# Delta layer: where VectorE sums the squared keys and scales the keys within a step

## The chip, the cores and the metric

The program runs on one core of one Trainium2 chip, in float32. Its time is the device time of one execution in microseconds; lower is better. The core's engines are TensorE (PE in the profile; PEld are its weight loads), VectorE (DVE), ScalarE (ACT), GpSimd (POOL) and SyncE (SP, which here only issues DMAs). Each works through its own instructions in the order in which they were written, and they meet at semaphores.

## The reference

Four layers stand one behind the other, each with a layer norm ahead of it and added to its input: a delta network, a mixture of 8 experts, an attention over the heads, and a second mixture of experts. The change is in the first, for x of 4 x 1024 rows of 256:

```
Q, K, V = x@Wq, x@Wk, x@Wv          # 16 heads of 64
beta = sigmoid(x@Wbeta + b_beta)
K = K / max(norm(K), 1e-12)         # per row and head
for each t:                          # W starts at zero, 64 x 64 per head
    err  = v_t - W k_t
    W    = W + beta_t * outer(err, k_t)
    o_t  = W q_t
out = O @ Wout
```

The sum of squared keys is what norm(K) needs, and the scaling of the keys is the division.

## The kernel before

The recurrence over 1024 positions is taken in chunks of C = 64. Two of the four sequences are worked on together, one in the lower and one in the upper 64 partitions, so that the layer has NB = 32 blocks of 128 rows: 16 chunks of one pair of sequences, then 16 of the other. In a block the recurrence is a triangular system of 64 unknowns for each of 32 matrices (16 heads, 2 sequences). The products of the keys among themselves (`gram`) give the system; its 16 x 16 diagonal blocks are inverted by forward substitution, and matmuls put the inverse of the whole together (`cross`, `inverse`, `first`, `second`, `solve`).

**How the blocks go around.** The products G lie with 64 rows in the partitions. VectorE writes G (L587), SyncE writes it to memory (L334) and reads the 128 diagonal blocks back with one block to a partition (L340, tile dl_blk). VectorE then substitutes, rows 1 to 15 of all 128 blocks at once: two instructions a row, a product (L603) and a reduction (L607), each as wide as the row. L613 writes the turned copy; SyncE writes both to memory (L345) and reads them back in the layout of the matmuls (L353, L357); GpSimd spreads them on the diagonal (L402, L408), and TensorE takes up `cross` with the result.

**How the keys come about.** TensorE multiplies x with Wk (L782, tile dl_low). ScalarE squares the result (L484, tile dl_Y, which also holds the first solution Y later in the step). VectorE sums each head's 64 squares and puts a floor under the sum (`sum_squares`, L570 and L572); ScalarE takes the root (`norms`, L489, with a table load ahead of it); VectorE takes the reciprocal and scales the keys (`keys`, L576 and L579, tile dl_K). TensorE then turns them (`turn_keys`, L797), then the next block's normalised rows (`turn_x`, L766, from `normalise`, L553 and L556).

**What sets the order.** Each engine has a list of (stage, lag), which `steps` runs through once a step: in step s a stage works on block s - lag. A list is the order of an engine's instructions in each of its steps; nothing is moved by a scheduler. So in one step VectorE makes the keys of block s (lag 0), substitutes for block s - 1 (lag 1) and solves with block s - 2 (lag 2). TensorE's list is: gram (lag 1), values, cross (2), keys (0), recall, inverse (2), queries (0), first (2), turn_keys (0), turn_x (-1), second, answer_state, solve (2), the router's turn (4), project (3), rates (-1), answer_new (2), the router's logits (4), new_state (2). ScalarE's is: squares (0), keep_rest, keep_inverse (2), norms (0), two deviations, keep_queries (0), keep_first (2, L517), keep_xc (-1), keep_keys (0), and so on. SyncE's is: blocks_out (1), tokens (-2), residual_rows (2), blocks_in (1), store (4), inverses_out, inverses_in (1).

Of the kernel before, what the change touches and what calls it, by code (L numbers as in the profile page):

```python
# [133 lines left out]
def delta_layer(nc, consts, x, Wq, Wk, Wv, Wbeta, b_beta, Wout, emptied, Wr, W1, W2, cap, slots, base_out, hand):  # L134
# [9 lines left out]
    GATE, ROUTE, SEND = 4, 5, 6  # L144
# [3 lines left out]
    with ExitStack() as ctx:  # L148
# [110 lines left out]
        def since(eng, s, n):  # L259

            if n > 0:
                eng.wait_ge(s, n)
# [9 lines left out]
        def steps(order):  # L272

            for s in range(-1, NB + SEND):
                for stage, lag in order:
                    if 0 <= s - lag < NB:
                        stage(s - lag)
# [266 lines left out]
        def _(dve):  # L544
# [50 lines left out]
            def substitute(first, last):  # L595

                def run(b):
                    if first == 1:
                        dve.wait_ge(blk_in, 16 * (b + 1))
                        since(dve, t_out, 16 * b)  # L600
                    for t in range(first, last):
                        since(dve, column, COLUMNS * b + 2 * t - 2)
                        dve.tensor_tensor(part[:, 0:t, 0:t], TB2[:, 0, 0:t, 0:t].rearrange("p s c -> p c s"),  # L603
                                          blk[:, 0:t, t].unsqueeze(1).broadcast_to([P, t, t]), ALU.mult
                                          ).then_inc(column, 1)
                        dve.wait_ge(column, COLUMNS * b + 2 * t - 1)
                        dve.tensor_reduce(TB2[:, 0, t, 0:t], part[:, 0:t, 0:t], AX.X, ALU.add, negate=True  # L607
                                          ).then_inc(column, 1)
                return run
# [132 lines left out]
            for t in range(SUB):  # L742
                dve.memset(TB2[:, 0, t, t:t + 1], 1.0).then_inc(state0, 1)
            dve.wait_ge(state0, 3 + SUB)
            steps([(gram, 1), (causal, 1), (keep_x, 2), (substitute(1, 3), 1), (statistics, -1), (substitute(3, 6), 1),
                   (sum_squares, 0), (substitute(6, 8), 1), (keys, 0), (normalise, -1), (m_inverse_root, GATE),
                   (substitute(8, 11), 1), (add_second, 2), (substitute(11, 14), 1), (scale_u, 2),
                   (substitute(14, SUB), 1), (turn, 1), (choose, ROUTE), (rates_z, -1), (residual, 3), (rates, -1),
                   (m_statistics, 3), (keep_logits, GATE), (new_state, 2), (keep_counts, ROUTE), (assign, ROUTE)])
# [1093 lines left out]
```

## Time and profile before

| | |
|---|---|
| Time, median of 3 runs | 3066.88 us (3065.01 to 3070.02) |
| The profiled execution | 3065.18 us |
| its span | 3063.4 us |
| TensorE busy, share of the span | 94% |
| VectorE busy | 54% |
| ScalarE busy | 38% |
| GpSimd busy | 15% |

The delta layer takes about the first 1,070 us. The layers behind it do not begin before its last rows are routed. A row of a timeline has the start in us, the length in us, engine and line, the operation with the tile written and the tiles read, and in brackets, where the engine stood still before it, for how long and what released it. Where many alike stand together the length is that of the whole group, and x is their number. A tile's name hides which buffer it is: m_rows holds keys and queries for the matmuls in this layer, and dl_U is also the tile of X.

### The profile page before, as it was taken

What the parts mean: (1) busy time and instruction counts of PE and PEld (TensorE: products, weight loads), DVE (VectorE), ACT (ScalarE), POOL (GpSimd) and SP (SyncE); (2) the same over time, 40 slices, a digit from 0 to 9 for tenths busy, and PEclk for the clock granted to TensorE, in tenths of its full rate; (3) what the DMA queues carried; (4) which work ended last, traced back from release to release, by engine and by line L of the source; (5) the groups of instructions that cost most, each with busy time, mean ns of one, the idle gap of its engine ahead of it and who ended that gap; (6) DMA issues with size and microseconds to landing.
All of it is one profiled execution on the core that took longest, in us unless ns stands there. A gap on an engine that the chain in (4) does not pass through costs nothing. (4 is left out here: it accounts for less than half of the span.)

```text
span 3063.4 us, 75789 instructions
## 1 busy us (share of the span) xinstructions
PE 2868.0 (94%) x32180; PEld 1824.6 (60%) x32180; DVE 1668.3 (54%) x3906; ACT 1162.8 (38%) x2019; POOL 467.9 (15%) x331
## 2 busy tenths in 40 slices
PE   5999999999999769996999999999999999999979
PEld 3777777777777547775444455444545445454556
DVE  3666666676767412222666546666466654656531
ACT  2333333333333100012555535555355553555321
POOL 1232333334343221111000000000000100001011
PEclk9999999999999979998999999999999999999979
DMA  6232323223232322204000001000010000000133
GB/s 184 43 63 47 60 48 57 53 49 70 57 68 45 103 98 93 93 15 117 1 1 1 1 1 42 1 8 6 1 42 1 6 1 20 9 1 1 69 97 103
DMA packets 354929, 135.78 MB, mean 44 GB/s; under 512 B 284491, under 2 KB 342710, under 8 KB 354594
## 3 DMA queue, kind: packets, MB, share of 16 engines
q1 hardware_dynamic: 335714, 98.85, 14.4%
q10 hardware_dynamic: 13120, 20.97, 2.1%
q0 software_dynamic: 5760, 11.12, 1.1%
q8 instruction: 256, 4.19, 0.6%
q14 instruction: 79, 0.64, 0.1%
HBM read 79.58 MB, written 55.28 MB: 44 GB/s over the span
## 5 line engine op out<-in xcount | busy, mean ns | idle before, releaser
L1340 ACT ACTIVATE at_E<-at_ring,at_ntop 128x1024 f32<-128x1024 f32 x512 | 570.4, 1114 | 723.2 <-DVE at_ntop L1439 723.0
L1439 DVE TENSOR_REDUCE at_ntop<-at_ring 128x1 f32<-128x1024 f32 x512 | 603.2, 1220 | 246.4 <-PE at_ring L1720 246.4
L1720 PE MATMUL at_ring<-m_rows,at_K 64*128 64x512 f32 x2048 | 510.2, 616 | 3.0 <-ACT at_E L1340 2.6
L1757 PE MATMUL at_mix<-at_E,at_Vs 128*64 128x512 f32 x2048 | 495.9, 605 | 0.0
L1720 PEld LDWEIGHTS at_ring<-m_rows,at_K 64*128 64x128 f32 x2048 | 176.6, 186 | 330.9 <-issue 167.3
L1676 PEld LDWEIGHTS at_ring<-m_w,m_w 128*128 128x128 f32 x1016 | 174.4, 191 | 203.9 <-issue 189.7
L1676 PE MATMUL at_ring<-m_w,m_w 128*128 128x256 f32 x1016 | 288.6, 408 | 0.6 <-ACT m_w L1322 0.6
L1757 PEld LDWEIGHTS at_mix<-at_E,at_Vs 128*64 128x64 f32 x2048 | 124.2, 136 | 181.2 <-issue 156.8
L603 DVE TENSOR_TENSOR dl_part<-dl_TB,dl_blk 128x1 f32<-128x1 f32 (+14 forms) x480 | 146.0, 304 | 150.6 <-DMA dl_blk<-dl_g_blocks 140.6
L1103 PE MATMUL m_bank<-m_w,m_hid 128*128 128x256 f32 (+1 forms) x896 | 198.4, 380 | 0.7 <-DVE m_hid L1043 0.7
L1446 DVE RECIPROCAL at_rsum<-at_esum 128x2 f32<-128x2 f32 x256 | 42.2, 165 | 272.5 <-ACT at_E L1340 268.1
L1103 PEld LDWEIGHTS m_bank<-m_w,m_hid 128*128 128x128 f32 (+1 forms) x896 | 158.1, 178 | 38.0 <-issue 7.1
L1084 PE MATMUL m_bank<-m_rowsT,m_w 128*128 128x320 f32 (+1 forms) x768 | 179.7, 395 | 0.9 <-DVE m_rowsT L1028 0.9
L484 ACT ACTIVATE dl_Y<-dl_low 128x1024 f32<-128x1024 f32 x32 | 32.8, 1024 | 355.6 <-PE dl_low L782 355.6
L1084 PEld LDWEIGHTS m_bank<-m_rowsT,m_w 128*128 128x128 f32 x768 | 136.3, 195 | 42.6 <-DVE m_rowsT L1028 1.6
L392 POOL TENSOR_TENSOR dl_B<-dl_G,m_cst 128x1024 f32<-128x1024 f32 x64 | 149.4, 2354 | 42.3 <-DVE dl_G L587 42.3
L1683 PEld LDWEIGHTS at_ring<-m_w,m_w 128*128 128x128 f32 x1016 | 148.8, 191 | 10.4
L1683 PE MATMUL at_ring<-m_w,m_w 128*128 128x128 f32 x1016 | 153.6, 275 | 0.0
L1298 POOL DMA_INDIRECT slots<-at_row,at_slot_in x32 | 31.4, 981 | 713.6 <-DVE at_slot_in L1544 509.8
L1010 ACT ACTIVATE m_hid<-m_bank 128x320 f32<-128x320 f32 x64 | 28.0, 437 | 289.0 <-PE m_bank L1084 289.0
L1305 POOL TENSOR_TENSOR at_row<-at_row,at_b_o 128x2048 f32<-128x2048 f32 x4 | 18.1, 4534 | 765.5 <-DMA at_row<-x 765.5
L782 PE MATMUL dl_low<-m_w,dl_xc 128*128 128x512 f32 x256 | 124.7, 632 | 4.6 <-DVE dl_PT L592 4.6
(212 smaller groups left out, 3921.8 us busy)
## 6 DMA issues: line engine op xcount, KB each, us to landing
dl_g_blocks<-dl_G SPq DMA_DIRECT2D x64, 256.0 KB, 4.2
m_w<-L_ffn_W ACTq DMA_DIRECT2D x10, 1024.0 KB, 6.4
m_w<-L_ffn_w ACTq DMA_DIRECT2D x10, 1024.0 KB, 6.4
dl_t_blocks<-dl_TB SPq DMA_DIRECT2D x32, 256.0 KB, 2.2
slots<-dl_empty SPq DMA_DIRECT2D x25, 260.0 KB, 9.1
m_w<-L_ffn_W SPq DMA_DIRECT2D x6, 1024.0 KB, 10.5
m_w<-L_ffn_w SPq DMA_DIRECT2D x6, 1024.0 KB, 9.2
m_rows<-slots SPq DMA_DIRECT2D x8, 650.0 KB, 4.2
```

Source lines behind the costliest of these rows:

```text
L392: pool.tensor_tensor(heads(dst[:, b % 2]), heads(G[:]), by_head(cst[:, C_LVL + l * C:C_LVL + (l + 1) * C]), ALU.mult).then_inc(done, 1)
L603: dve.tensor_tensor(part[:, 0:t, 0:t], TB2[:, 0, 0:t, 0:t].rearrange("p s c -> p c s"), blk[:, 0:t, t].unsqueeze(1).broadcast_to([P, t, t] ...
L782: last = pe.matmul(c_ps[:, i], xc[:, b % NXC, k], wk[:, k, i * 512:(i + 1) * 512], start=(k == 0), stop=(k == KD - 1))
L1084: product = pe.matmul(bank[2 + n % 4][:, 0:half], w1[u][:, k, f * P:(f + 1) * P], rowsT[:, k, q * half:(q + 1) * half], start=(k == 0), st ...
L1103: product = pe.matmul(bank[6 + j % 2][0:rp, 0:D], hid[:, f, j * rp:(j + 1) * rp], w2[u][:, f], start=(f == 0 and not biased), stop=(f == F ...
L1340: act.activation(E[:, i], ring[(2 * g + h) % 3][:].rearrange("p i s -> p (i s)"), ACT.Exp, bias=ntop[:, i:i + 1], accum_out=esum[:, i:i + ...
L1439: dve.tensor_reduce(ntop[:, i:i + 1], ring[(2 * g + h) % 3][:].rearrange("p i s -> p (i s)"), AX.X, ALU.max, negate=True).then_inc(ntop_ok, 1)
L1446: dve.reciprocal(rsum[:, i:i + 2], esum[:, i:i + 2]).then_inc(rsum_ok, 1)
L1676: last = pe.matmul(ps, w[:, k, a * P:(a + 1) * P], xT[b % 2][:, k, cols], start=(k == 0), stop=(k == KD - 1))
L1683: last = pe.matmul(ps, xT[b % 2][:, k, t * P:(t + 1) * P], wv[:, k, a * P:(a + 1) * P], start=(k == 0), stop=(k == KD - 1))
L1720: last = pe.matmul(ring[(2 * g + h) % 3][:, q], K[HEAD[h], n % 2, t * P:(t + 1) * P], Q[HEAD[h], n % 2, q * 512:(q + 1) * 512], start=True ...
L1757: last = pe.matmul(mix[HEAD[h], q], Vs[:, i], E[:, i, q * 512:(q + 1) * 512], start=(t == 0), stop=(t == TB - 1))
```

## The change

In VectorE's list `sum_squares` is moved from behind the substitution's rows 3 to 5 to a place ahead of its row 1, and `keys` from behind rows 6 and 7 to a place ahead of them. The stages themselves stay as they are.

```diff
-            steps([(gram, 1), (causal, 1), (keep_x, 2), (substitute(1, 3), 1), (statistics, -1), (substitute(3, 6), 1),
-                   (sum_squares, 0), (substitute(6, 8), 1), (keys, 0), (normalise, -1), (m_inverse_root, GATE),
+            steps([(gram, 1), (causal, 1), (keep_x, 2), (sum_squares, 0), (substitute(1, 3), 1), (statistics, -1), (substitute(3, 6), 1), (keys, 0),
+                   (substitute(6, 8), 1), (normalise, -1), (m_inverse_root, GATE),
```

What it makes of VectorE's instructions in a step in the middle of the layer, ahead of the substitution (L592 and L620 are the last before it, L603 and L607 its first row; + is now, - was before):

```order
 L592 TENSOR_TENSOR dl_PT<-dl_low,m_cst 128x1024
 L620 TENSOR_TENSOR dl_U<-dl_chain,m_cst 128x1024
+L570 TENSOR_REDUCE dl_ss<-dl_Y 128x16
+L572 TENSOR_SCALAR dl_ssc<-dl_ss 128x16
 L603 TENSOR_TENSOR dl_part<-dl_TB,dl_blk 128x1
 L607 TENSOR_REDUCE dl_TB<-dl_part 128x1
```

The sum and its floor stand ahead of the instruction that waits for the diagonal blocks. The same step from the fifth row of the substitution on, where the two stages stood before (dl_ss and dl_ssc are the sum and its floor, dl_K the scaled keys, dl_rstd begins the normalised rows of the next block, L553 and L556):

```order
 L607 TENSOR_REDUCE dl_TB<-dl_part 128x5
-L570 TENSOR_REDUCE dl_ss<-dl_Y 128x16
-L572 TENSOR_SCALAR dl_ssc<-dl_ss 128x16
+L576 RECIPROCAL dl_rkn<-dl_kn 128x16
+L579 TENSOR_TENSOR dl_K<-dl_low,dl_rkn 128x1024
 L603 TENSOR_TENSOR dl_part<-dl_TB,dl_blk 128x6x6
 L607 TENSOR_REDUCE dl_TB<-dl_part 128x6
 L603 TENSOR_TENSOR dl_part<-dl_TB,dl_blk 128x7x7
 L607 TENSOR_REDUCE dl_TB<-dl_part 128x7
-L576 RECIPROCAL dl_rkn<-dl_kn 128x16
-L579 TENSOR_TENSOR dl_K<-dl_low,dl_rkn 128x1024
 L553 RECIPROCAL dl_rstd<-dl_std 128x1
```

The reciprocal and the scaling follow on the fifth row; rows six and seven stand between the keys and the normalised rows. And VectorE's first step of all, in which there is no substitution yet:

```order
 L564 TENSOR_SCALAR dl_ez<-dl_ez 128x16
 L566 RECIPROCAL dl_beta<-dl_ez 128x16
+L570 TENSOR_REDUCE dl_ss<-dl_Y 128x16
+L572 TENSOR_SCALAR dl_ssc<-dl_ss 128x16
 L547 BN_STATS dl_bn<-dl_x_ln 128x6
 L549 BN_AGGR dl_mv<-dl_bn 128x2
-L570 TENSOR_REDUCE dl_ss<-dl_Y 128x16
-L572 TENSOR_SCALAR dl_ssc<-dl_ss 128x16
 L576 RECIPROCAL dl_rkn<-dl_kn 128x16
 L579 TENSOR_TENSOR dl_K<-dl_low,dl_rkn 128x1024
```

There the statistics of the next block's rows (L547, L549) now stand between the sum and the scaled keys. On the other engines and on SyncE's queue nothing is moved.

## Rows read from the trace of the kernel before

**Rows 1.** Waits of TensorE, 0 to 1040 us, then 100 to 1000: total us, times, longest.
```profile
PE dl_low L797 <- DVE dl_K L579: 39.4, 31, 4.2
...
PE dl_low L797 <- DVE dl_K L579: 34.5, 29, 2.0
PE dl_chain L759 <- POOL dl_T L402: 4.7, 8, 1.3
```
**Rows 2.** Timeline of TensorE, in one step.
```profile
412.04 1.16 PE L759 MATMUL dl_chain<-dl_T,dl_B 64*64 64x64 f32 x64 [0.35 <-POOL dl_T L402]
...
422.56 1.16 PE L759 MATMUL dl_chain<-dl_R,dl_TT 64*64 64x64 f32 x64
...
425.04 1.09 PE L797 MATMUL dl_low<-m_cst,dl_K 128*128 128x128 f32 x8 [1.32 <-DVE dl_K L579]
425.96 0.38 PE L766 MATMUL dl_rest<-m_cst,dl_xn 128*128 128x128 f32 x2
426.28 1.16 PE L759 MATMUL dl_chain<-dl_Y,dl_B 64*64 64x64 f32 x64
...
429.12 1.12 PE L759 MATMUL dl_chain<-dl_R,dl_TT 64*64 64x64 f32 x62
```
**Rows 3.** Timeline of VectorE, the same step.
```profile
418.93 0.16 DVE L603 TENSOR_TENSOR dl_part<-dl_TB,dl_blk 128x1 f32<-128x1 f32 x1 [4.44 <-DMA dl_blk<-dl_g_blocks]
...
419.59 0.42 DVE L547 BATCH_NORM_STATS2 dl_bn<-dl_x_ln 128x6 f32<-128x256 f32 x1
...
421.27 1.21 DVE L570 TENSOR_REDUCE dl_ss<-dl_Y 128x16 f32<-128x1024 f32 x1
...
422.60 0.22 DVE L603 TENSOR_TENSOR dl_part<-dl_TB,dl_blk 128x36 f32<-128x36 f32 x1
...
423.48 0.24 DVE L576 RECIPROCAL dl_rkn<-dl_kn 128x16 f32<-128x16 f32 x1
423.75 1.23 DVE L579 TENSOR_TENSOR dl_K<-dl_low,dl_rkn 128x1024 f32<-128x1024 f32 x1
...
425.09 0.41 DVE L556 TENSOR_SCALAR dl_xn<-dl_x_ln,dl_mv,dl_rstd 128x256 f32<-128x256 f32 x1
...
427.50 1.22 DVE L626 TENSOR_TENSOR dl_R<-dl_R,dl_chain 128x1024 f32<-128x1024 f32 x1 [0.20 <-PE dl_chain L759]
...
430.87 1.22 DVE L631 TENSOR_TENSOR dl_U<-dl_chain,dl_beta 128x1024 f32<-128x1024 f32 x1
```
**Rows 4.** Timeline of ScalarE, the same step.
```profile
416.87 1.02 ACT L484 ACTIVATE dl_Y<-dl_low 128x1024 f32<-128x1024 f32 x1 [11.08 <-PE dl_low L782]
...
419.96 1.28 ACT L489 ACT_TABLE_LOAD   x1
...
424.12 1.01 ACT L517 ACTIVATE dl_Y<-dl_chain 128x1024 f32<-128x1024 f32 x1
```
**Rows 5.** Timeline of GpSimd, this step and the next.
```profile
410.10 1.89 POOL L402 TENSOR_TENSOR dl_T<-dl_TS,m_cst 128x1024 f32<-128x1024 f32 x1 [14.70 <-DMA dl_TS<-dl_t_blocks]
...
413.80 4.67 POOL L392 TENSOR_TENSOR dl_B<-dl_G,m_cst 128x1024 f32<-128x1024 f32 x2
...
440.41 1.89 POOL L402 TENSOR_TENSOR dl_T<-dl_TS,m_cst 128x1024 f32<-128x1024 f32 x1 [12.71 <-DMA dl_TS<-dl_t_blocks]
```
**Rows 6.** Timeline of SyncE's queue: the turned inverses go out.
```profile
402.97 0.36 SPq L345 DMA_DIRECT2D dl_t_blocks<-dl_TB  x1
...
434.33 0.36 SPq L345 DMA_DIRECT2D dl_t_blocks<-dl_TB  x1
```
**Rows 7.** TensorE's long waits for the keys; by windows, busy us, clock, DMA share, GB/s.
```profile
300.05 1.09 PE L797 MATMUL dl_low<-m_cst,dl_K 128*128 128x128 f32 x8 [1.88 <-DVE dl_K L579]
...
392.73 1.09 PE L797 MATMUL dl_low<-m_cst,dl_K 128*128 128x128 f32 x8 [2.03 <-DVE dl_K L579]
...
579.89 1.09 PE L797 MATMUL dl_low<-m_cst,dl_K 128*128 128x128 f32 x8 [1.82 <-DVE dl_K L579]
...
394.00:398.00 4.00, 4.00 (x119) 3.97 (x120) 2.74 (x8) 1.30 (x2) 1.32 (x2) 0.59 0.17 37
```

## The prediction

> **What bounds the kernel now.** Four views, read in this order. First the table of waits of TensorE over the delta layer, since the page gives TensorE 94% of the span: what is left to win is in the few microseconds in which it stands still. The reader is to see that one wait holds nearly all of them: the transposes of the keys (L797) stand still for the scaled keys (L579) 31 times and 39.4 us in all. Between 100 and 1000 us it is 29 times and 34.5 us, never over 2.0; the other two are at the start, one of 4.2 and one of 0.7 to 0.8. The next wait, for the expanded inverses (L402, GpSimd), comes 8 times and costs 4.7 us [rows 1]. Second, one step of the layer on TensorE and on VectorE [rows 2, 3]: what stands ahead of L579 on VectorE, and what TensorE does behind it. Third, the same step on ScalarE, GpSimd and the DMA queue [rows 4 to 6], for what may be late next. Fourth, the longest of the waits, and what the clock did behind one [rows 7].
>
> A step lasts 31.09 us: nine of them lie between the first and the last row of [rows 7], 579.89 - 300.05 = 279.84.
>
> In the step shown TensorE is done with its block of 64 matmuls at 422.56 + 1.16 = 423.72, and L797 starts at 425.04, after 1.32 us of idleness. VectorE was idle for 4.44 us until 418.93, waiting for the diagonal blocks from memory. From there it has no gap: five rows of the substitution (to 421.27), the sum of squares and its floor (1.33 us, to 422.60), rows six and seven (0.88 us, to 423.48), the reciprocal (0.27), the keys (423.75 to 424.98). But the squares were ready on ScalarE at 416.87 + 1.02 = 417.89 [rows 2 to 4]. So 1.33 us of work lies behind a DMA for which it has no need.
>
> **The change, part by part.** Nothing is added or removed: 32 sums, floors, reciprocals and scalings stay, and no DMA moves on any queue. What counts is when each starts.
>
> *The sum of squares goes into the idle time.* It can start 0.06 us behind the squares (the lag between L579's end, 424.98, and L797's start), and the next instruction 1.33 us later: 417.89 + 0.06 + 1.33 = 419.28. The blocks were there at 418.93, so the substitution starts 0.35 us later than now, with 1.33 us less in front of the keys.
>
> *The keys go ahead of rows six and seven*: 0.88 us more. The fifth row ends at 419.28 + (421.27 - 418.93) = 421.62. Then the reciprocal needs ScalarE's root: its table is loaded at 419.96 + 1.28 = 421.24, and a root of 16 columns that lasts as long as the reciprocal of 16 columns (0.27, an estimate) is done at 421.51, just in time [rows 3, 4]. The keys start at 421.89 and not at 423.75, end at 423.12, and L797 may go at 423.18. TensorE comes there at 423.72: the 1.32 us are gone with 0.54 to spare.
>
> *What is late next.* (a) The normalised rows (L556) now have rows six and seven ahead of them: 421.89 + (425.09 - 423.75) + 0.88 = 424.11, ready at 424.58 with 0.41 and 0.06. TensorE gets to L766 at 423.72 + (425.96 - 425.04) = 424.64. Spare 0.06. (b) ScalarE's copy L517 waits for the matmuls that end at 423.72: ready at 423.72 + 0.06 + 1.01 + 0.06 = 424.85; TensorE needs it at 423.72 + (426.28 - 425.04) = 424.96. Spare 0.11. (c) The addition L626 can start when VectorE is free: before at 427.30, now 419.28 + 8.37 - 1.33 = 426.32. TensorE would release it at 427.50 - 1.32 = 426.18, so VectorE is 0.14 late; its result is there at 427.60, and the solve wants it at 429.12 - 1.32 = 427.80. No wait. (d) The turned inverses go out 0.14 us late against TensorE for the same reason: 434.33 moves by 1.18 where TensorE moves by 1.32 [rows 2 to 4, 6].
>
> *From this step to all.* The lengths are the same in every step; what differs is how long after the squares the blocks arrive, and the wait w follows it: here 1.04 us and w = 1.32, so the lead is w - 0.28. The start of the substitution slips by 1.39 - (w - 0.28) = 1.67 - w, and the keys gain 2.21 - (1.67 - w) = w + 0.54. So up to w = 1.67 each spare above stays as it is. Over that, the keys gain 2.21 and (a) lacks w - 1.73. Four waits are that long, 1.88 to 1.82 in [rows 7] with the longest 2.0 [rows 1]: 0.3 at most each, 0.9 in all. The 29 steps give 34.5 - 0.9 = 33.6 us.
>
> *The start.* The block with the wait of 4.2 us gets what its keys gain: at least 2.21 - 0.9 = 1.3, at most 2.2, as its blocks come later or earlier; I take 1.4. For the very first keys the statistics of the next block (0.42 and an aggregate of some 0.2) now stand between the sum and the keys: 0 to 0.6 us lost, partly beside ScalarE's root; I take 0.4 [rows 1, 3].
>
> *The expanded inverses.* In 8 steps TensorE waits for them already; each grows by 0.14: 1.1 us. If the others were all at their limit it would be 29 x 0.14 = 4.1. I take 1.3, since [rows 1] shows 21 of 29 with no wait.
>
> *The clock.* Behind the wait of 2.03 us that ended at 392.73, TensorE was granted 0.59 of its clock between 394 and 398 us: a stretch at 1.2 GHz, where full is 2.4. That costs up to 4 x 0.41 = 1.6 us. With the wait at 0.3 us the dip should not come. The dip is there in this execution; another may not have it, so I take 1.2 for it, between 0 and 1.6 [rows 7]. The Trainium skill has the rule for this ("TensorE: Matmul & The Clock Gate", What's actually happening): in its words, "the default state is throttled, and activity releases the throttle"; by that rule the removed idleness can only help, the trace agrees, and without it the sum would be 1.2 us smaller.
>
> *A cost that the trace does not show*: a sum of squares beside GpSimd's products. GpSimd works on L392 until 413.80 + 4.67 = 418.47 [rows 5], and the moved sum starts at 417.95. If one had to await the other, the start would slip by up to 0.52 us a step; a gain can be excluded, since no work leaves either. I take nothing, as [rows 3] has reductions and products of one length each. The rule of the Trainium skill ("SBUF — State Buffer", Who interferes with whom) is that VectorE and GpSimd share one port pair as an exclusive lock, and that a tensor_reduce on this chip never takes part in it; by it the cost is 0, by the lock without that exception it is the 0.52.
>
> **Sum.** 33.6 + 1.4 - 0.4 - 1.3 + 1.2 = 34.5 us. The profiled execution took 3065.2 us (span 3063.4 and 1.8 around it): 3030.7. The median before, 3066.9, is 1.7 above that execution, so the median after is 3032. The experts and the attention behind the layer start earlier and are not changed. Bounds: 33.6 + 1.3 - 0.6 - 4.1 = 30.2 and 33.6 + 2.2 + 1.6 = 37.4, so 3029 to 3037 for this case.
>
> **The rivals.**
> A. *The round trip of the inverses becomes the bound.* The squares now hold back the substitution, which closes a loop: from the cross products (412.04) to the squares 5.85; sum and floor 1.39; substitution to the turned inverses going out 434.33 - 418.93 - 1.33 - 0.20 = 13.87; to GpSimd's start 440.41 - 434.33 = 6.08; its 1.89 and 0.06. That is 29.14 us, against a step of 31.09 - 1.16 = 29.93 after the change. The block before had 410.10 - 402.97 = 7.13 in place of 6.08: 30.19. If all were so, each step would lose 0.26 more, 29 x 0.26 = 7.5, and the time would be 3040 [rows 2 to 6]. For it: such round trips occur. Against it: only 8 of 29 steps wait.
> B. *The sum waits for GpSimd.* With 0.52 us more, (a) lacks 0.46 in each step: 13.3 us, 3045. For it: the two overlap here. Against it: no row in which a reduction is stretched, and the port rule above.
> C. *Slower.* The same loop as in A with a longer round trip, as the transfers now meet others: it beats today's step from 31.09 - 29.14 = 1.95 us more, that is 8.0 us from the inverses going out to GpSimd; at 8.5 each step lasts 31.56 and loses 0.47, 29 x 0.47 = 13.6, 3080. Against it: 6.1 and 7.1 us in the rows, and no DMA is moved on its queue.
> D. *No change*: the keys are early and TensorE stands still as long for something else, above all (a) or (b), whose spares are 0.06 and 0.11: only if the lengths behind the spares were off by over a microsecond. 3067.
>
> **How the numbers follow.** Forecast 0.72, A 0.12, B 0.09, C 0.04, D 0.03. A difference of 0.2% (6 us) is about what a measurement of this kernel can tell from no change. Faster by more: the forecast, A and B, 0.93. Within: 0.03. Slower: 0.04. The range takes the forecast's 3029 to 3037, A's 3040 and B's 3045, and the same distance below for a clock that is held better elsewhere: 3024 to 3045.
>
> **What would show it.** L797's wait for L579 under 2 us in all between 100 and 1000. L570 right behind L592 or L620 with VectorE idle until ScalarE's L484, and the idleness for the blocks shrunk from some 4.4 to about 3 us or less. L766 waiting for L556 in about four steps, 0.1 to 0.3 each. L402's waits at TensorE some 6 us in all (A: over 12). The step at 29.9 us. I am wrong if L797 still waits (the root is late: (a) and the fifth row tell), if L570 lasts over 1.3 us or begins late behind the squares (B), or if L402's wait has taken the place of L579's (A, C).

## The result: 3027.7 us, 1.3% faster

| | before | after |
|---|---|---|
| Median | 3068.45 us (4 runs) | 3027.68 us (4 runs) |
| Fastest to slowest | 3065.01 to 3078.58 | 3025.26 to 3030.56 |
| The profiled execution, and its span | 3065.18, 3063.4 | 3025.26, 3023.4 |

The ratio of after to before is 0.9868, with a 95% interval of 0.9855 to 0.9882. The forecast was 3032 us, with 3029 to 3037 for its own case: the median lies 4.3 us below it and 1.3 below that case's lower end. The spans differ by 40.0 us where the sum gave 34.5, and the extra 5.5 us have to be found.

**The waits.** TensorE's waits from 100 to 1000 us in the profile after (engine, line, what it waited for; total us, times, longest):

```profile
PE dl_chain L759 <- POOL dl_T L402: 3.9, 8, 1.3
...
PE dl_low L797 <- DVE dl_K L579: 1.5, 1, 1.5
...
PE dl_rest L766 <- DVE dl_xn L556: 0.6, 2, 0.3
```

The 29 waits and 34.5 us of [rows 1] have become one wait of 1.5 us. The expanded inverses (L402) cost 3.9 us in place of 4.7, and the normalised rows (L556) are late twice, by 0.6 us in all.

**One step.** VectorE's timeline after, the step that answers to [rows 3]:

```profile
401.02 1.22 DVE L570 TENSOR_REDUCE dl_ss<-dl_Y 128x16 f32<-128x1024 f32 x1 [3.43 <-ACT dl_Y L484]
...
402.38 0.16 DVE L603 TENSOR_TENSOR dl_part<-dl_TB,dl_blk 128x1 f32<-128x1 f32 x1
...
404.71 0.24 DVE L576 RECIPROCAL dl_rkn<-dl_kn 128x16 f32<-128x16 f32 x1
404.99 1.22 DVE L579 TENSOR_TENSOR dl_K<-dl_low,dl_rkn 128x1024 f32<-128x1024 f32 x1
...
407.19 0.41 DVE L556 TENSOR_SCALAR dl_xn<-dl_x_ln,dl_mv,dl_rstd 128x256 f32<-128x256 f32 x1
```

ScalarE's in the same step, the squares and the root:

```profile
399.96 1.02 ACT L484 ACTIVATE dl_Y<-dl_low 128x1024 f32<-128x1024 f32 x1 [11.15 <-PE dl_low L782]
...
404.36 0.22 ACT L489 ACTIVATE dl_kn<-dl_ssc 128x16 f32<-128x16 f32 x1
```

And TensorE's, which answers to [rows 2]:

```profile
405.65 1.16 PE L759 MATMUL dl_chain<-dl_R,dl_TT 64*64 64x64 f32 x64
406.74 1.09 PE L797 MATMUL dl_low<-m_cst,dl_K 128*128 128x128 f32 x8
407.67 0.42 PE L766 MATMUL dl_rest<-m_cst,dl_xn 128*128 128x128 f32 x2
408.02 1.16 PE L759 MATMUL dl_chain<-dl_Y,dl_B 64*64 64x64 f32 x64
```

None of these four has a bracket. VectorE now stands still for the squares and no longer for the blocks, which are there when the sum is done. The sum starts at 401.02, 0.04 us behind the squares (399.96 + 1.02 = 400.98), and the substitution at 402.38. The keys start 2.61 us behind that, as forecast, and end at 406.21. With the lag of 0.06 us L797 could go at 406.27, and TensorE is through at 405.65 + 1.16 = 406.81: 0.54 us to spare, the predicted figure.

**The account.** The same 29 steps, from the start of L797 in the third block to its start in the last, by windows (window and its length; busy us and count of PE, PEld, DVE, ACT, POOL; clock, DMA share, GB/s). First before, then after:

```profile
82.27:988.96 906.69, 854.80 (x21214) 673.81 (x21209) 602.54 (x1552) 315.49 (x434) 312.57 (x186) 0.99 0.30 55
```

```profile
82.29:948.64 866.35, 848.41 (x21216) 668.89 (x21209) 599.14 (x1552) 320.93 (x433) 313.76 (x186) 1.00 0.32 58
```

| of the 40.3 us | before | after | gained |
|---|---|---|---|
| L797 waits for the keys | 34.5 | 1.5 | 33.0 |
| waits for the inverses (L402) | 4.7 | 2.6 | 2.1 |
| all other idleness | 12.7 | 13.8 | -1.1 |
| TensorE busy | 854.8 | 848.4 | 6.4 |

All 40 us are thus found in these steps (the parts are rounded), and a step lasts 866.35 / 29 = 29.87 us. The last row is the surprise: the same matmuls took 6.4 us less. Nothing was taken from them. What differs is the clock, whose share stands in the third column from the end: 0.99 before, 1.00 after. Cut finer, all that is missing before lies in three stretches at or near 1.2 GHz; the parts of them that weigh most:

```profile
90.00:96.00 6.00, 5.09 (x152) 4.91 (x148) 3.16 (x8) 1.13 (x2) 0.00 (x0) 0.51 0.37 70
392.00:398.00 6.00, 5.27 (x128) 5.04 (x130) 4.64 (x14) 2.13 (x3) 1.95 (x2) 0.72 0.12 25
666.00:670.00 4.00, 3.55 (x5) 1.63 (x6) 1.44 (x2) 0.00 (x0) 3.91 (x2) 0.61 0.69 149
```

Length times (1 - clock) is the clock that a stretch lost. Added up in slices of 2 us over the 29 steps it is 6.8 us before and 0.0 after. That the two numbers, 6.8 us of clock and 6.4 of busy time, come so close is why I put the latter down to the former.

How firm the parts are, the second trace of each kernel tells (the runs `before_again` and `after_again` below). There the same 29 steps take 907.98 us before and 870.18 after, 37.8 less: 37.0 for the keys (39.2 and 2.2), -1.8 for the inverses (2.5 and 4.3), 5.9 of busy time, and -3.3 of other idleness. The keys and the busy time are gained in both pairs, and the sign of the inverses changes.

### The profile page after: what moved, and what is told of

It is laid out like the page before. It is cut to its first block and busy times, and to the rows that moved or that the text cites. A ratio compares the mean times of both kernels' runs of the same rounds, so it can differ in the third digit from the quotient of the medians.

```text
span 3023.4 us, 75789 instructions
## 1 busy us (share of the span) xinstructions
PE 2863.1 (95%) x32180; PEld 1819.9 (60%) x32180; DVE 1663.9 (55%) x3906; ACT 1169.5 (39%) x2019; POOL 469.4 (16%) x331
## 5 line engine op out<-in xcount | busy, mean ns | idle before, releaser
L1084 PEld LDWEIGHTS m_bank<-m_rowsT,m_w 128*128 128x128 f32 x768 | 136.3, 195 | 42.7 <-DVE m_rowsT L1028 1.6
L1683 PEld LDWEIGHTS at_ring<-m_w,m_w 128*128 128x128 f32 x1016 | 148.8, 191 | 10.4
L603 DVE TENSOR_TENSOR dl_part<-dl_TB,dl_blk 128x1 f32<-128x1 f32 (+14 forms) x480 | 143.8, 300 | 16.0 <-DMA dl_blk<-dl_g_blocks 5.8
L1056 DVE SCALAR_TENSOR_TENSOR m_ans<-m_bank,m_rows 128x256 f32<-128x256 f32 (+1 forms) x56 | 27.0, 482 | 187.1 <-PE m_bank L1103 187.1
```

Of the source, the lines that this page charges most:

```text
L1084: product = pe.matmul(bank[2 + n % 4][:, 0:half], w1[u][:, k, f * P:(f + 1) * P], rowsT[:, k, q * half:(q + 1) * half], start=(k == 0), st ...
L1683: last = pe.matmul(ps, xT[b % 2][:, k, t * P:(t + 1) * P], wv[:, k, a * P:(a + 1) * P], start=(k == 0), stop=(k == KD - 1))
```

## Experiments

"Clock lost" is that sum from 100 to 1000 us, unless another window is named. Each experiment's diff is against the changed kernel, and each ratio is to the kernel before.

### The sum alone, and the keys alone

`squares_only` moves the sum and leaves the keys where they were:

```diff
-(sum_squares, 0), (substitute(1, 3), 1), (statistics, -1), (substitute(3, 6), 1), (keys, 0), (substitute(6, 8), 1),
+(sum_squares, 0), (substitute(1, 3), 1), (statistics, -1), (substitute(3, 6), 1), (substitute(6, 8), 1), (keys, 0),
```

> Only the sum of squares is moved ahead of the substitution's first row; the keys stay behind rows six and seven. Theory (each microsecond by which the keys come earlier is a microsecond of L797's wait, up to the wait itself): the keys gain 2.21 - (1.67 - w) - 0.88 = w - 0.34, so each of the 29 steps keeps a wait of about 0.34 us, 0.4 to 0.8 in the longest: about 10 us for L797 between 100 and 1000 us, against 34.5 before and 1.5 in the changed kernel. Time about 9 us above the changed kernel, 3037. Rival (the gain is the clock's and the wait only went elsewhere): L797's wait falls as told, but the time stays within 3 us of the changed kernel or of the kernel before.

Measured: 3045.38 us, ratio 0.9933 (0.9914 to 0.9953), so 20 us gained, where 3037 was expected. TensorE's waits from 100 to 1000 us, and the row of one ordinary step:

```profile
PE dl_low L797 <- DVE dl_K L579: 15.5, 28, 2.8
...
414.13 1.09 PE L797 MATMUL dl_low<-m_cst,dl_K 128*128 128x128 f32 x8 [0.46 <-DVE dl_K L579]
```

An ordinary step keeps 0.46 us and not 0.34: in the trace the keys start 3.61 us behind the substitution, where I had 3.49 from the rows. The rest is clock, 5.1 us lost in the 29 steps where the changed kernel lost none, and a wait of 2.8 us in the one step of which more is said below.

`keys_only` leaves the sum behind the fifth row and puts the keys right behind it:

```diff
-(keep_x, 2), (sum_squares, 0), (substitute(1, 3), 1), (statistics, -1), (substitute(3, 6), 1), (keys, 0),
+(keep_x, 2), (substitute(1, 3), 1), (statistics, -1), (substitute(3, 6), 1), (sum_squares, 0), (keys, 0),
```

> Only the keys are moved ahead of rows six and seven; the sum of squares stays behind row five, so the reciprocal stands right behind the floor and waits on VectorE for ScalarE's root. Theory: the root starts 0.04 behind the floor and is ready some 0.3 later, so the keys start 0.4 to 0.5 us earlier than before and not 0.88: L797 keeps 34.5 - 29 x 0.45 = 21 us between 100 and 1000. VectorE stands 0.3 to 0.4 us in each step, which makes the substitution later. Time 3067 - 13 = 3054, or up to 4 more if the inverses are late for it. Rival (the 0.88 us count in full): 25 us less, 3042.

Measured: 3067.29 us over 10 runs against 3064.72 over 13, ratio 1.0004 (0.9992 to 1.0016). No gain at all: this expectation missed by 13 us. The waits of TensorE, then one step on TensorE, then VectorE in it:

```profile
PE dl_low L797 <- DVE dl_K L579: 22.7, 28, 3.4
PE dl_rest L766 <- DVE dl_xn L556: 8.0, 27, 0.3
...
420.82 1.16 PE L759 MATMUL dl_chain<-dl_R,dl_TT 64*64 64x64 f32 x64
422.99 1.09 PE L797 MATMUL dl_low<-m_cst,dl_K 128*128 128x128 f32 x8 [1.01 <-DVE dl_K L579]
424.38 0.44 PE L766 MATMUL dl_rest<-m_cst,dl_xn 128*128 128x128 f32 x2 [0.29 <-DVE dl_xn L556]
...
417.39 0.16 DVE L603 TENSOR_TENSOR dl_part<-dl_TB,dl_blk 128x1 f32<-128x1 f32 x1 [4.63 <-DMA dl_blk<-dl_g_blocks]
...
421.42 0.25 DVE L576 RECIPROCAL dl_rkn<-dl_kn 128x16 f32<-128x16 f32 x1 [0.28 <-ACT dl_kn L489]
421.71 1.23 DVE L579 TENSOR_TENSOR dl_K<-dl_low,dl_rkn 128x1024 f32<-128x1024 f32 x1
...
423.91 0.41 DVE L556 TENSOR_SCALAR dl_xn<-dl_x_ln,dl_mv,dl_rstd 128x256 f32<-128x256 f32 x1
```

The reciprocal waits 0.28 us for ScalarE's root, so the keys come only 0.50 us earlier than before against the substitution (4.32 us behind its start, 4.82 before). The normalised rows, with rows six and seven still ahead of them, even come 0.36 us later (6.52 for 6.16), for the most part because VectorE has stood still for the root. TensorE pays once for each, 0.29 us of it shown in the bracket of L766. A stage whose input is late also shows less idleness than it costs. From the starts of the stages, as means over 27 steps of each trace (us from the start of a stage to the start of the next):

```
stage                    before  keys_only  squares_only  after
cross                     1.17     1.17        1.18       1.18
first (and L797's wait)   2.38     1.99        1.72       1.15
turning the keys (L797)   0.93     1.40        0.96       0.97
turning the rows (L766)   0.31     0.38        0.32       0.36
the whole step           31.28    31.34       30.53      29.95
```

L797 to L766 takes 0.47 us more than before, with 0.29 of it in the table of waits. What keys_only wins in front of L797 (0.39) it gives back in the two stages behind (0.47 and 0.07). So the two moves are not worth parts that add up: the sum alone brings 20 us, the keys alone nothing, and the keys on top of the sum another 18.

### The two kernels once more, for the clock

> The changed kernel once more, for the interval and for a second profile of it. Expected 3027 to 3029, ratio 0.987. Theory on the clock (the stretches at 1.2 GHz between 100 and 1000 us follow TensorE's waits of about 2 us and do not come each time): none or one such stretch here, as the long waits for the keys are gone, and the sum of busy TensorE over the steps as in the first profile (848 us over 29 steps) within 3. Rival (the stretches fall by chance on either kernel): two or three of them here as in the profile of the kernel before.

> The kernel before once more, for a second profile: where TensorE's clock is at 1.2 GHz between 82 and 989 us, which took 6.8 us of clock in its first profile (three stretches) and 0 in that of the changed kernel. Theory (tied to the long waits): one to four stretches here again, 2 to 8 us. Rival (a trait of that one execution): none here, and then 5 us of the 40 between the profiles are not the change's.

After: 3027.4 us, ratio 0.9874 (0.9855 to 0.9894). Before, one run: 3070.72 us. Clock lost in the 29 steps: 0.0 in the second trace of after, 6.8 in the second trace of before. Before has other stretches this time. Three of them start behind a long wait for the keys, of 2.09, 3.72 and 1.86 us, the fourth (654 to 660) behind a wait of 1.79 us for VectorE's counts of the router (L698). The first such wait, and the windows behind the three:

```profile
452.50 1.09 PE L797 MATMUL dl_low<-m_cst,dl_K 128*128 128x128 f32 x8 [2.09 <-DVE dl_K L579]
...
452.00:458.00 6.00, 5.50 (x134) 5.33 (x136) 4.77 (x15) 1.91 (x3) 1.95 (x2) 0.72 0.11 25
678.00:682.00 4.00, 3.80 (x86) 3.48 (x88) 2.59 (x11) 1.60 (x3) 2.90 (x3) 0.65 0.01 2
742.00:748.00 6.00, 5.45 (x132) 5.28 (x134) 4.84 (x15) 1.96 (x3) 4.01 (x4) 0.72 0.18 48
```

Which waits are followed by a stretch changes from execution to execution. In the first trace of before only one of the three is behind the keys (392); those at 88 and 666 are behind the products (L631) and the tile of L592, and both of these waits are still there after, with no stretch behind them in either trace. So 1.7 us of the first trace's 6.8, and about 5.1 of the second's (three stretches of 1.7), lie behind what the change removed. The others were absent twice; whether by luck, the runs don't settle.

### The keys later: what the clock does with longer waits

```diff
-(substitute(3, 6), 1), (keys, 0), (substitute(6, 8), 1), ..., (substitute(8, 11), 1), (add_second, 2),
+(substitute(3, 6), 1), (substitute(6, 8), 1), ..., (substitute(8, 11), 1), (keys, 0), (add_second, 2),
```

> The changed kernel with the keys behind the substitution's tenth row; the squares are still summed first. The keys then start 6.05 us behind the substitution's start and L797 waits some 2.9 us in every step. By the waits alone: 3027 + 31 x 2.9 = 3117. Theory on the clock (a wait of TensorE of about 2 us or more brings a stretch at 1.2 GHz behind it in some of the steps): eight or more such stretches between 100 and 1000 us, each 2 us of work or somewhat less, so 15 us or more on top, 3130 to 3150. Rival (the stretches fall by chance, three at most): 3113 to 3120.

Measured: 3145.39 us, ratio 1.0249 (1.0219 to 1.0279). Clock lost: 37.6 us, in some 20 stretches. TensorE's waits, one of them, and the window behind it:

```profile
PE dl_low L797 <- DVE dl_K L579: 73.0, 26, 3.4
...
327.05 1.25 PE L797 MATMUL dl_low<-m_cst,dl_K 128*128 128x128 f32 x8 [2.77 <-DVE dl_K L579]
...
326.00:332.00 6.00, 4.95 (x116) 4.62 (x118) 2.29 (x3) 1.30 (x2) 0.00 (x0) 0.72 0.11 25
```

Against the changed kernel it is 117.7 us slower. The 29 steps last until 1072 us here, so the window to 1000 leaves three of them out. Over all 29 the waits for the keys are 80.4 us and the clock lost is 42.7; the steps are 114.8 us longer than in the changed kernel, 79.8 of it idleness and 35.0 busy time. The time forecast with the clock's cost in it, 3130 to 3150, held. A wait of 2.8 us here costs nearly half as much again as the waits table shows. The Trainium skill ("TensorE: Matmul & The Clock Gate", What's actually happening) has the mechanism, a default state that is throttled until activity releases it; the windows at 0.72 behind a wait agree with it.

### What else the moved sum could cost: its place ahead of keep_x

```diff
-(gram, 1), (causal, 1), (keep_x, 2), (sum_squares, 0), (substitute(1, 3), 1),
+(gram, 1), (causal, 1), (sum_squares, 0), (keep_x, 2), (substitute(1, 3), 1),
```

> The changed kernel with the sum of squares one place further up, ahead of X (L620). VectorE then stands still for the squares with X behind it in its queue, although X's input is there. Theory: X is done 2.7 us behind the squares, TensorE's stage that takes it comes 0.15 us ahead of them, so it waits 2.8 us in each step: 3027 + 30 x 2.8 = 3111, and more by the clock's stretches at 1.2 GHz if those follow long waits (3120 to 3140). Rival (a place in VectorE's idle time is as good as another): 3027 to 3030.

Measured: 3156.55 us, ratio 1.0292 (1.0264 to 1.0319); some 16 us over the upper end of what was expected, though the mechanism is the one named:

```profile
PE dl_chain L759 <- DVE dl_U L620: 70.5, 26, 2.7
...
415.87 1.62 PE L759 MATMUL dl_chain<-dl_TT,dl_U 64*64 64x64 f32 x64 [2.71 <-DVE dl_U L620]
```

The sum waits for the squares, and what stands behind it on VectorE waits with it. L620 is such an instruction, and TensorE needs it within the same step. The clock is the part I had too small: 42.7 us lost, and 47.8 over all 29 steps, where the expectation left 9 to 29. One place later in the list the same wait costs nothing, since the substitution waits for its blocks anyway.

### The spares of the changed kernel: rows first, and the turned copy later

`rows_first` puts the normalised rows ahead of rows six and seven, for the spare (a) of 0.06 us:

```diff
-(keys, 0), (substitute(6, 8), 1), (normalise, -1), (m_inverse_root, GATE),
+(keys, 0), (normalise, -1), (substitute(6, 8), 1), (m_inverse_root, GATE),
```

> The changed kernel with the normalised rows (L553, L556) taken ahead of the substitution's rows six and seven as well, right behind the keys. In the changed kernel TensorE goes from L797 to L766 in 0.97 us and on to the next stage in 0.36, against 0.93 and 0.31 in the kernel before. Theory (the normalised rows are the next late thing, by some 0.1 us a step): these go back to 0.93 and 0.31, 29 x 0.09 = 2.6 us less, 3025. Rival (nothing waits there that counts): within 1 us of the changed kernel, 3027.

Measured: 3028.8 us, ratio 0.9872 (0.9851 to 0.9893): no difference from the changed kernel. The waits at L766 are gone, and the two turning stages are back at 0.93 and 0.31 us from 0.97 and 0.36. The 0.97 was a mean of unlike steps: in 26 of 29 the changed kernel takes 0.93 there too, and 1.1 to 1.4 in three. Against it L402's waits are 7.8 us in that trace for 3.9, and 1.7 us of clock were lost.

`turn_later` holds the turned inverses back by a fill of 700 columns ahead of L613, 0.64 us in its trace:

```diff
 def turn(b):
+    dve.memset(filler[:], 0.0)
     dve.wait_ge(column, COLUMNS * (b + 1))
```

> The changed kernel with a fill of 700 columns (0.6 us, a tile that nothing reads) on VectorE ahead of the turned copy of the inverses, once a step. It makes the round trip of the inverses longer by 0.6 to 0.65 us and takes nothing else. Theory (that round trip has about 0.8 us to spare in the ordinary step): only the nine steps that wait for L402 already pay it in full and four more in part, 7 us, 3034. Rival (the round trip is the bound now): 29 x 0.65 = 19 us, 3046. Other rival (TensorE's own work alone is the bound): 0.

Measured: 3034.08 us, ratio 0.9895 (0.9874 to 0.9917), 6.7 us over the changed kernel where 7 was expected. TensorE's wait for the inverses (the two lines added shift the numbers by 1 or 2):

```profile
PE dl_chain L761 <- POOL dl_T L403: 7.3, 8, 2.0
```

The 29 steps are 5.3 us longer in its trace than in the first of the changed kernel: 3.1 are longer waits at L402 (5.7 for 2.6), and 1.7 are clock. But the second trace of the changed kernel has 4.3 us at L402, and the intervals of the two kernels overlap a little, so 6.7 is a rough figure and its parts are rougher. But it is far from the 0.64 x 29 = 18.6 us of a loop that bounds each step: most steps have more than 0.64 us to spare. The round trip does not bound the changed kernel.

### An attempt at more: the turned inverses ahead of the products

The inverses are the largest wait that is left. `turn_first` sends them out earlier by putting the scaled products (scale_u, L631, 1.2 us) behind the turned copy; TensorE had been 2.4 us behind L631.

```diff
-(substitute(11, 14), 1), (scale_u, 2), (substitute(14, SUB), 1), (turn, 1), (choose, ROUTE),
+(substitute(11, 14), 1), (substitute(14, SUB), 1), (turn, 1), (scale_u, 2), (choose, ROUTE),
```

> The changed kernel with the scaling of the solution (L631) moved behind the substitution's last rows and the turned copy (L613). In the changed kernel L631 ends at 414.10 us and the stage of TensorE that takes it starts at 416.91; behind the copy it would end at about 416.3, in time by 0.6. The turned inverses go out 1.14 us earlier. Theory (the round trip of the inverses is what is left in 7 to 9 of 29 steps): L402's waits between 100 and 1000 us fall from 3.9 to 5.8 us to 1 or less, 3 to 5 us gained, 3023. Rival (the transfer, not its start, sets the end, or L631 becomes late): within 1 us of the changed kernel or slower.

Measured: 3048.53 us over 6 runs, ratio 0.9937 (0.9921 to 0.9953). That is 21 us slower than the changed kernel, where 5 faster was expected. The waits for L402 are gone. In their place, TensorE's waits:

```profile
PE dl_chain L759 <- issue: 13.6, 18, 1.5
PE dl_low L759 <- issue: 9.0, 14, 1.2
...
PE dl_low L759 <- DVE dl_U L631: 1.7, 7, 0.3
```

"Issue" is idleness in which the engine waited for nothing that the profile shows; the kernel after has 3.5 and 2.0 us of it in the same two groups. One of these, on VectorE and on TensorE:

```profile
397.15 1.21 DVE L631 TENSOR_TENSOR dl_U<-dl_chain,dl_beta 128x1024 f32<-128x1024 f32 x1
...
398.51 1.19 PE L759 MATMUL dl_low<-dl_PT,dl_U 64*64 64x64 f32 x64 [0.23 <-DVE dl_U L631]
...
401.15 0.63 PE L759 MATMUL dl_low<-m_rows 64*64 64x128 f32 x14
402.81 1.74 PE L759 MATMUL dl_low<-m_rows 64*64 64x128 f32 x50 [1.02 <-issue]
```

TensorE has stood still for the products for 0.23 us and starts on them 0.15 us behind their end; the expectation had them in time by 0.6 us. It stands still once more 3 us later, in the middle of a group of 64 alike matmuls, for 1.02 us.

The gaps are the largest part of the loss and not all of it. In the profiled execution, the slowest of the six (3053.11 us), the 29 steps are 27.9 us longer than in the changed kernel: 16.4 more of "issue", 3.9 more of waits for L631, 10.4 more busy time (6.8 us of clock were lost), and 2.8 less of the rest.

`turn_and_rows` has both moves:

> As turn_first, and with the normalised rows ahead of rows six and seven, which alone gave nothing (3028.8 us) although TensorE's two steps took 0.93 and 0.31 us again and not 0.97 and 0.36. Theory (that gain of 0.09 us a step went into the wait for the inverses): with the round trip shortened it comes out, 2 to 3 us under turn_first, 3020 to 3021. Rival (it was no gain): as turn_first.

Measured: 3045.39 us over 6 runs, ratio 0.9934 (0.992 to 0.9948). The 3 us between it and `turn_first` lie within what the runs of each vary by (3044.0 to 3049.8 here, 3041.7 to 3053.1 there), so the gain expected of the rows is not shown; the loss is.

Two theories for the gaps. One: the inverses' DMAs, now earlier, meet something that TensorE needs. The other: it is the order on VectorE, by which the input of L759 comes just in time. Two kernels hold back the DMAs and keep the order, the reading in and the writing out:

```diff
 def inverses_in(b):
     sp.wait_ge(t_out, 16 * (b + 1))
+    since(sp, n_ps, b)
```

> As turn_first (the turned copy ahead of the scaling of the solution), with one wait more on SyncE's queue: the inverses are read back (L353, L357) only once TensorE has done the step's last stage, new_state. turn_first took 3048.5 us and not the 3023 expected; its profile has TensorE standing still for 'issue' 33 times and 22.8 us between 100 and 990 us, 19 of them and 17.0 us within 5 us behind L353, where the changed kernel has 14 times, 5.5 us, and 2 times, 0.4 us. Theory (while those small rows are read back, TensorE's own instructions come late, and it shows only where its stages are of many short matmuls, as new_state and the products of the keys are): with the reading moved behind new_state the idleness for issue falls to 12 us or less and the time to 3026 to 3036. Rival (the earlier copy or the later L631 is to blame, not the reading): the issue idleness stays over 18 us and the time at 3045 or more.

Here `sp.wait_ge(beta_ps, upto(b + 3))` stands ahead of the write (L345), so that it goes out later:

> As turn_first (the turned copy ahead of the scaling of the solution), with one wait more on SyncE's queue ahead of L345: the inverses are written out only once TensorE has done the step's stage rates, some 0.6 us later in TensorE's order of work than in the changed kernel, and over 1 us later than in turn_first. Holding back the reading alone (turn_held) left 29 gaps for issue and 18.3 us, so the reading is not to blame. In turn_first 19 of 33 such gaps begin 3.5 to 6.2 us behind L345, in turn_held 17 of 29 begin 3.5 to 5.6 us behind it, in the changed kernel 4 of 14. Theory (the write-out delays what TensorE needs next of its own instructions, and from here the delay falls into a stage of long matmuls): the gaps fall to 20 or fewer and 9 us or less, L402's waits rise to some 8 us, 3030 to 3036. Rival (the order on VectorE, L631 behind the copy, is to blame): 27 gaps or more, 17 us or more, 3044 to 3060.

Measured: `turn_held` 3057.39 us over 5 runs, ratio 0.9948 (0.9932 to 0.9964), `write_held` 3060.21 over 7, ratio 0.9975 (0.9963 to 0.9986). The gaps stay in both:

```profile
PE dl_chain L760 <- issue: 11.1, 16, 1.3
PE dl_low L760 <- issue: 6.5, 11, 1.1
```

```profile
PE dl_chain L760 <- issue: 11.7, 16, 1.6
PE dl_low L760 <- issue: 9.9, 15, 1.3
```

The transfers did move. Against TensorE's first matmul that reads the products, the reading in is issued 2.6 us later in `turn_held` than in `turn_first`, and the writing out 1.5 us later in `write_held`. The gaps behind that matmul begin 3.5 to 6.2 us behind the writing out in `turn_first` and 2.1 to 4.4 in `write_held`, but 2.2 to 4.6 us behind the matmul in both: they stay with the products and not with the DMA. So the theory of the DMAs falls, in both its forms. What is left is the order on VectorE, and with it the lead, the time from the end of L631 to the first matmul that reads it, taken from the traces between 100 and 980 us, beside the "issue" gaps in the 9 us behind that matmul:

```
kernel           mean lead, us   steps with a gap   gaps, us
before               2.49            6 of 28           2.0
after                2.44            4 of 29           1.2
after_again          2.47            3 of 29           1.2
rows_first           2.40            4 of 29           1.3
turn_first           0.35           19 of 28          17.0
turn_and_rows        0.24           17 of 29          14.4
turn_held            0.30           17 of 28          13.5
write_held           0.31           21 of 28          18.1
```

The eight fall into two groups with nothing between them. That a lead of some 0.3 us in place of 2.4 goes along with the gaps is shown, and no more than that. All four kernels of the second group have the same order on VectorE as well, so the two are not told apart; and among their own steps a shorter lead does not make a gap likelier (38 of 59 steps with 0.15 us or less, where TensorE mostly had to wait for the products, have one, and 27 of 33 with 0.4 to 1.1 us). How the gaps come about stays open. A kernel with the order of `turn_first` and a product made earlier would be the test of the lead; it was not tried.

None of these kernels beats the changed one.

## Why the prediction came out as it did

**The waits for the keys: held.** Forecast 33.6 us of 34.5. Measured 33.0. The step shown agrees to 0.01 us in its start of the substitution (1.40 us behind the squares, forecast 1.39), in the keys behind it (2.61) and in the spare (0.54). What is missing is one step that the sum did not see. It took each spare as the same in all steps as long as w stays under 1.73. In the step of the router's counts VectorE still waits for the blocks, behind the sum, and L797 stands still for 1.54 us, as it did for 1.20 before:

```profile
646.93 0.16 DVE L603 TENSOR_TENSOR dl_part<-dl_TB,dl_blk 128x1 f32<-128x1 f32 x1 [2.01 <-DMA dl_blk<-dl_g_blocks]
...
650.82 1.09 PE L797 MATMUL dl_low<-m_cst,dl_K 128*128 128x128 f32 x8 [1.54 <-DVE dl_K L579]
```

The blocks themselves are late in that step, and earlier squares cannot help. The second pair of traces gives 37.0 us for the keys, so the 33.0 is not firm to better than some 4 us: the kernel before does not wait the same in each execution (34.5 and 39.2).

**The normalised rows, (a): the spare held, the count did not.** The spare was given as 0.06 us, and in the step shown L556 ends 0.07 us ahead of L766, at the limit but with no wait. Four waits of 0.1 to 0.3 us were forecast, for the four steps with the longest waits before. The trace has two, 0.6 us in all: one in such a step, and one in the step of the router's counts, which the sum did not see. What I had not seen is that they alone can undo the gain of the keys, as in `keys_only`. (b), ScalarE's copy L517, and (c), the addition L626, cause no wait within the 29 steps.

**The inverses, L402: not decided.** The term was -1.3 us, as the turned inverses were taken to come 0.14 us late against TensorE. They do come later: from the start of L797 to their going out (L345) it is 9.48 and 9.47 us on the mean in the two traces of after, 9.38 and 9.42 before. Yet in the first pair of traces the waits fell by 2.1 us in the 29 steps, and by 0.8 in the window of [rows 1]; in the second pair they rose by 1.8 in the same steps. (That window reaches further into the layer after the change: it takes in its last two steps, where TensorE also waits for L506, L517 and L626, 1.1 to 1.7 us each.) By the same window it is 5.8 us in the second trace of after and 7.8 in that of `rows_first`, against 4.7 and 2.5 in the two of before. A term of 1 us in these waits is smaller than what they vary by from one execution to the next, and the traces don't tell whether they grew.

**The clock: the term that was mis-sized.** I took 1.2 us, bounded at 1.6, from the one stretch behind the wait of 2.03 us. The profiled pair gained 6.4 us in busy time, 6.8 in clock. The step that failed is that I looked at the clock behind one wait, and not over all of the layer; the sum over slices was to be had before. Two more stretches were in the same trace. Behind the keys' waits, though, the two traces of before have 1.7 and 5.1 us, so the fair size of the term is about 1.7 to 5, and the 6.4 us hold a part that may be luck.

**The start: half right.** The block with the long wait gained 1.4 us as forecast (2.74 where it was 4.16):

```profile
54.24 1.54 PE L797 MATMUL dl_low<-m_cst,dl_K 128*128 128x128 f32 x6 [2.74 <-DVE dl_K L579]
```

The very first keys came 0.5 us later, at 34.03 for 33.53, near the 0.4 taken, but that is luck: the sum itself started 0.36 us later, as the squares did. From the start of the sum to the keys it is 2.14 us in both traces of after and 2.00 in both of before, so the statistics cost 0.14. But at the third block both kernels are at 82.3 us, and the net gain of 1.0 is gone. From 40 to 80 us the clock lost 8.5 us after and 6.8 before, which would be enough to swallow it. But in the second trace of after it lost only 5.1, and the third block was at 82.36 all the same. Where that 1 us went stays open.

**The terms together.** 34.5 was 33.6 + 1.4 - 0.4 - 1.3 + 1.2. It came to 33.0 for the keys, 0.0 at the start, 2.1 for the inverses, 6.4 for busy time, and -1.1 of other idleness: 40.3 by the windows. Without the clock's 6.4 and the one of 1.2, forecast and measurement are 33.3 and 33.9. That closeness is in part luck: the start, the inverses and the other idleness were each off by 1 to 3 us and cancel, and in the second pair the same figure is 37.8 - 5.9 = 31.9.

**The rivals.** A, the round trip as the bound, with L402's waits over 12 us and 3040: they are 3.9, and the step is 29.87 us. That 29.9 was forecast is no proof to two digits: the 31.09 it starts from is the mean of nine steps, and over all 29 a step before lasts 906.69 / 29 = 31.27, so that the gain is 1.39 us a step and not 1.16. C, the same loop at a longer round trip: nothing of it. B, a sum that waits for GpSimd: in the step shown GpSimd's products ran until 401.56, beside the sum, and all 29 sums between 100 and 1000 us last alike (minimum, median, maximum in ns):

```profile
L570 DVE TENSOR_REDUCE dl_ss<-dl_Y x29: 1219/1220/1221, 104.6 to 942.9; 128x16 f32<-128x1024 f32 x29
```

D, no change since (a) takes over: not here, but it is just what happened to `keys_only`.

## What to carry to other kernels

Look on the engine that makes the late tile for work that stands behind a wait it does not need, and put it ahead of that wait; then check whether the next tile of the same engine moves as well, since an earlier first tile alone can be worth nothing. Price idleness of TensorE above what the waits table shows: add up the granted clock over the whole stage, in slices, and not behind one wait. And do not spend the lead of an operand as if it were spare: giving up 2.4 us of it, which looked free, went with a loss of 21 us here.

## What the runs showed of the hardware that was not expected

Waits of TensorE do not cost in proportion. Over the 29 steps of this layer, with the waits for the keys alone counted: one wait, of 1.5 and 2.2 us, and no clock lost in two traces of the changed kernel; 29 waits of 1.2 and 1.4 us on the mean, a few of them 1.8 to 3.7, and 1.7 and 5.1 us of clock lost behind them in two traces of the kernel before (6.8 in all in each); 29 waits of 2.8 us on the mean, and 42.7 us lost, in `keys_late`.

Operands that arrive 0.3 us ahead of TensorE, in place of 2.4, go with gaps of up to 1.6 us in which it waits for nothing that the profile shows, microseconds later and in the middle of groups of short matmuls (64 matmuls of 64 x 64 or 64 x 128): 17.0 us in 28 steps of `turn_first` against 1.2 in 29 of the changed kernel. Holding back the DMAs did not remove them.
